# Gate and up products over three PSUM banks, all small tasks over the two score banks

## The diff under test

The two banks of `g` and `u` and the bank `ob` are dealt anew: `g` and `u` products take three banks in turn (`up_of`), and what was in `ob` joins the tasks of `sm` in one rotation over the two banks `sm0`, `sm1` (`SHARE`). Each of the two banks has its own pair of semaphores. A `g` or `u` product now waits for the reader of the product three before it. Copies and transposes that were ordered by the single bank get waits of their own. The places of a number of tasks are moved too.

```diff
-HEAD = {'mx': (0.1, 0.43, 0.75), 'st': (0.15, 0.222, 0.7), 'mask': 0.82}
-PACKED_HEAD = {'mx': (0.1, 0.28, 0.75), 'st': (0.179, 0.2, 0.6), 'mask': 0.92}
-GROUP = {'mn': (-0.22, -0.15, 0.02, 0.14), 'mT': 0.42, 'pv': 0.05, 'ot': 0.67, 'on': 0.99}
-PACKED_GROUP = {'mn': (-0.22, -0.2, -0.182, 0.19), 'mT': 0.42, 'pv': 0.1, 'ot': 0.57, 'on': 1.19}
+HEAD = {'mx': (0.1, 0.43, 0.75), 'st': (0.15, 0.689, 0.7), 'mask': 0.82}
+PACKED_HEAD = {'mx': (0.1, 0.275, 0.75), 'st': (0.179, 0.544, 0.6), 'mask': 0.92}
+GROUP = {'mn': (-0.22, -0.15, 0.02, 0.14), 'mT': 0.42, 'pv': 0.05, 'ot': 0.587, 'on': 0.68}
+PACKED_GROUP = {'mn': (-0.22, -0.2, -0.182, 0.19), 'mT': 0.447, 'pv': 0.1, 'ot': 0.57, 'on': 0.721}
...
-TAIL = {... 'router': 4.4, 'tk': 4.4, 'coefT': 0.6}
-PACKED_TAIL = {... 'router': 4.091, 'tk': 4.091, 'coefT': 0.8}
+TAIL = {... 'router': 4.4, 'tk': 4.4, 'coefT': 0.372}
+PACKED_TAIL = {... 'router': 3.798, 'tk': 4.091, 'coefT': 0.8}
...
-MOE_EVEN = {'u': 0.513, 'a': 0.25, 'b': 0.763, 'd': 2.813, 'h': 1.6}
-MOE_ODD = {'u': 0.65, 'a': 0.15, 'b': 0.658, 'd': 2.95, 'h': 0.9, 'hi': 1.9, 'lo': 2.0}
-FINISH = {'fin': 1.95, 'finT': 2.45, 'ln': (2.45, 2.5, 2.75), 'finx': (3.3, 3.6, 3.9, 4.2)}
+MOE_EVEN = {'u': 0.513, 'a': 0.25, 'b': 0.707, 'd': 2.671, 'h': 1.6}
+MOE_ODD = {'u': 0.65, 'a': 0.247, 'b': 0.658, 'd': 3.047, 'h': 0.997, 'hi': 1.997, 'lo': 2.0}
+FINISH = {'fin': 1.731, 'finT': 2.45, 'ln': (2.45, 2.5, 2.75), 'finx': (3.3, 3.6, 3.9, 4.2)}
...
-STEADY_ARGS = (-55.75, -46.0, 2, -64.5, (-59.15, -52.9, -49.4, -47.4, 0.3), -10.25, 0.27)
+STEADY_ARGS = (-55.75, -46.0, 2, -64.553, (-59.15, -52.9, -49.4, -47.4, 0.3), -10.303, 0.271)
...
+SHARE = BANK_SM + BANK_O
...
-        acc, pg, pu, ob = bank("acc"), bank("pg"), bank("pu"), bank("ob")
+        acc = bank("acc")
+        up_bank = bank("up0"), bank("up1"), bank("up2")
...
+        def bank_of(seg, task):
+
+            return seg.nth(SHARE, task) % 2
+
+        def after_bank(eng, seg, signals, task):
+
+            n = seg.nth(SHARE, task) if task else 0
+            if n:
+                eng.wait_ge(signals[n % 2], (n + 1) // 2)
+
+        def up_of(seg, task):
+
+            return up_bank[seg.nth(("g", "u"), task) % 3]
+
+        def up_free(eng, seg, task):
+
+            n = seg.nth(("g", "u"), task)
+            if n > 3:
+                kind, *unit = seg.up_tasks[n - 4]
+                after(eng, seg, *((a_done, ("a",), ("a", *unit)) if kind == "g" else (b_done, ("b",), ("b", *unit))))
...
-                    if kind in BANK_SM:
-                        bank_free(pe, seg, sm_free, BANK_SM, task, banks=2)
-                        sm = sm_of(seg, task)
-                    if kind in BANK_O:
-                        bank_free(pe, seg, ob_free, BANK_O, task)
+                    if kind in SHARE:
+                        b = bank_of(seg, task)
+                        if seg.nth(SHARE, task) > 2:
+                            pe.wait_ge(free[b], (seg.nth(SHARE, task) - 1) // 2)
+                        sm = ob = sm_bank[b]
...
-                        bank_free(pe, seg, a_done, ("g",), task)
+                        up_free(pe, seg, task)
...
-                        bank_free(pe, seg, b_done, ("u",), task)
+                        up_free(pe, seg, task)
```

More of the change, by code:

```diff
@@ L191, in __init__ @@
         self.numbers = {}
-        for kinds in (BANK_SM, BANK_O, LN, ("q", "k")) + tuple((k,) for k in {t[0] for t in tasks}):
+        self.up_tasks = [t for t in tasks if t[0] in ("g", "u")]
+        for kinds in (SHARE, LN, ("q", "k"), ("g", "u")) + tuple((k,) for k in {t[0] for t in tasks}):
             here = [t for t in tasks if t[0] in kinds]
@@ L303, in build @@
         xtok_in = sem("xtok_in")
-        sm_full, sm_free = sem("sm_full"), sem("sm_free")
-        ob_full, ob_free = sem("ob_full"), sem("ob_free")
+        full = sem("full0"), sem("full1")
+        free = sem("free0"), sem("free1")
         part1_done = sem("part1_done")
@@ L408, in tasks @@
                     if kind == "ld":
-                        after(sp, seg, sm_full, BANK_SM, ("v", n - 1, 0))
+                        after_bank(sp, seg, full, ("v", n - 1, 0))
                         sp.dma_start(xT_sb[:, :], xT[n]).then_inc(x_in, 16)
@@ L450, in tasks @@
                     if kind == "mT":
-                        after(sp, seg, sm_free, BANK_SM, (kind, n, i))
+                        after_bank(sp, seg, free, (kind, n, i))
                         dst = q_stack[QK_ROWS:QK_ROWS + PARTS, HG * i % RING:HG * i % RING + HG, :]
@@ L456, in tasks @@
                     if kind == "coefT":
-                        after(sp, seg, ob_free, BANK_O, task)
+                        after_bank(sp, seg, free, task)
                         sp.dma_start(coef_dram[par], coef_T[:, :]).then_inc(coef_stored, 16)
@@ L516, in tasks @@
                         w = wq_sb if kind == "q" else wk_sb
-                        pe.matmul(sm[:, :], w[:, :], xT_sb[:, :], start=True, stop=True).then_inc(sm_full, 1)
+                        pe.matmul(sm[:, :], w[:, :], xT_sb[:, :], start=True, stop=True).then_inc(full[bank_of(seg, task)], 1)
                     if kind == "v":
@@ L521, in tasks @@
                                            start=True, stop=True)
-                        mm.then_inc(sm_full, 1)
+                        mm.then_inc(full[bank_of(seg, task)], 1)
                     if kind == "mx":
@@ L555, in tasks @@
                         after(pe, seg, probs_ready, ("mask",), ("mask", n, HG * i + HG - 1))
-                        after(pe, seg, sm_free, BANK_SM, ("v", n, 0))
+                        after_bank(pe, seg, free, ("v", n, 0))
                         for kb in range(NT):
@@ L569, in tasks @@
                             after(pe, seg, acc_free, ("fin",), ("fin", n, 0))
+                        if kind == "ot":
+                            after_bank(pe, seg, free, ("pv", n, i))
+                        if kind == "attT":
+                            after_bank(pe, seg, free, ("ot", n, GROUPS - 1))
                         for t in range(NT):
@@ L573, in tasks @@
                             mm = pe.transpose(ob[:, t * P:(t + 1) * P], src, id_sb[:, :])
-                        mm.then_inc(ob_full, 1)
+                        mm.then_inc(full[bank_of(seg, task)], 1)
                     if kind == "oproj" or kind == "router":
+                        after_bank(pe, seg, free, ("attT" if kind == "oproj" else "x1T", n, 0))
                         lhs, rhs, wide = (ev, wo_sb, D) if kind == "oproj" else (x1T, rw_sb, E)
@@ L631, in tasks @@
                     if kind in ("q", "k"):
-                        after(act, seg, sm_full, BANK_SM, task)
+                        after_bank(act, seg, full, task)
                         after(act, seg, parts_stored, ("q", "k"), ("k", n - 1, 0), 16 * PARTS)
-                        act.activation(qk_parts[:, kind == "k", 0, :], sm_of(seg, task)[:, :], ACT.Copy)\
+                        act.activation(qk_parts[:, kind == "k", 0, :], sm_bank[bank_of(seg, task)][:, :], ACT.Copy)\
                             .then_inc(part1_done, 1)
@@ L645, in tasks @@
                             before = ("pv", n, h // HG - 1) if h else ("pv", n - 1, GROUPS - 1)
-                            after(act, seg, ob_full, BANK_O, before)
+                            after_bank(act, seg, full, before)
                         wide = sum(S - kb * P for kb in ST_PARTS[part])
@@ L651, in tasks @@
                     if kind in ("pv", "attT"):
-                        after(act, seg, ob_full, BANK_O, task)
-                        act.activation(ev[:, :], ob[:, :], ACT.Copy).then_inc(ob_free, 1)
+                        after_bank(act, seg, full, task)
+                        after_bank(act, seg, full, seg.last(("ot", "oproj", "finT"), task))
+                        act.activation(ev[:, :], ob[:, :], ACT.Copy).then_inc(free[bank_of(seg, task)], 1)
                     if kind == "x1T":
-                        after(act, seg, ob_full, BANK_O, task)
+                        after_bank(act, seg, full, task)
                         after(act, seg, coef_stored, ("coefT",), ("coefT", n - 1, 0), 16)
@@ L662, in tasks @@
                     if kind == "router":
-                        after(act, seg, ob_full, BANK_O, task)
+                        after_bank(act, seg, full, task)
                         act.activation(th[:, :, :].rearrange("p t e -> p (t e)"), ob[:, 0:NT * E], ACT.Tanh,
-                                       scale=0.5).then_inc(ob_free, 1)
+                                       scale=0.5).then_inc(free[bank_of(seg, task)], 1)
                     if kind == "coefT":
-                        after(act, seg, ob_full, BANK_O, task)
-                        act.activation(coef_T[:, :], ob[0:E, :], ACT.Copy).then_inc(ob_free, 1)
+                        after_bank(act, seg, full, task)
+                        act.activation(coef_T[:, :], ob[0:E, :], ACT.Copy).then_inc(free[bank_of(seg, task)], 1)
```

(33 more changed lines are left out.)

44 lines of the change are left out of this document (23 added, 21 removed).

## What the kernel has to compute

```python
# x: (8, 512, 128); 16 heads of 8; 64 experts of width 64, 8 chosen per token; one shared expert of width 128
def attn(x):
    q, k, v = (split_heads(x @ W.T) for W in (Wq, Wk, Wv))
    scores = where(causal, q @ k.T * 8 ** -0.5, -inf)
    return merge_heads(softmax(scores) @ v) @ Wo.T

def ffn(x):
    coef = route(x)          # sigmoid(x @ router.T), 4 of 8 groups, top 8, normalised, * 2.5
    g = einsum('th,ehi->tei', x, Wg)
    u = einsum('th,ehi->tei', x, Wu)
    moe = einsum('tei,eih->th', silu(g) * u * coef[:, :, None], Wd)
    return moe + (silu(x @ SWg) * (x @ SWu)) @ SWd

x = layernorm(x + attn(x))
x = layernorm(x + ffn(x))
```

## Baseline

| | |
|---|---|
| median of 3 runs | 1030.04 us |
| profiled execution, its own time | 1028.34 us |
| span of the profile | 1026.3 us |
| mean granted TensorE clock | 0.985 |
| TensorE matmul busy | 958.7 us (93%) |
| TensorE weight load busy | 576.6 us (56%) |
| VectorE busy | 810.6 us (79%) |
| ScalarE busy | 463.4 us (45%) |
| GpSimd busy | 623.0 us (61%) |

### Profiler output for the unedited kernel

The page is one execution under the profiler, slowest core; times in us unless marked ns, Lnnn a source line. Parts: engine busy times, 40 slices in busy tenths (PEclk is TensorE's granted clock), DMA queues, the critical chain, the costliest instruction groups (busy, mean ns, idle before and its releaser), DMA issues.

```text
span 1026.3 us, 16151 instructions
## 1 busy us (share of the span) xinstructions
PE 958.7 (93%) x5014; PEld 576.6 (56%) x5014; DVE 810.6 (79%) x2438; ACT 463.4 (45%) x882; POOL 623.0 (61%) x666
## 2 busy tenths in 40 slices
PE   5799989999999899999999999999999999988996
PEld 2344456665666556665566555665566556655553
DVE  5666767799978997799977997789977986587554
ACT  2344445445444445444444444454444445433332
POOL 2432227674776557675676657765676567766774
PEclk8699999999999999999999999999999999999999
DMA  8441053323633254323623244322633322322331
GB/s 296 133 148 59 27 169 128 116 83 101 199 106 116 87 164 134 116 79 99 206 98 115 95 141 148 128 74 80 215 91 118 103 94 90 97 87 90 102 112 63
DMA packets 63077, 120.79 MB, mean 118 GB/s; under 512 B 7056, under 2 KB 34576, under 8 KB 62608
## 3 DMA queue, kind: packets, MB, share of 16 engines
q1 hardware_dynamic: 62992, 119.76, 36.3%
HBM read 97.32 MB, written 22.02 MB: 116 GB/s over the span
## 4 chain that ended last, share of the span: by engine, by line
PE 59%; DVE 30%; issue 5%; DMA 2%; POOL 2%; ACT 1%; SPq 0%; POOLq 0%; DVEq 0%
PE acc L614 7%; DVE max_out L912 6%; PE sm L531 6%; DVE hid L985 5%; PE st L549 5%; PE pg L490 5%; PE ob L561 4%; PE pu L490 4%; DVE hid L976 4%; PE pg L492 4%; PE pg L491 4%; PE pu L492 4%; PE pu L491 4%; PE acc L486 3%; PE acc L604 2%
## 5 line engine op out<-in xcount | busy, mean ns | idle before, releaser
L728 POOL TENSOR_TENSOR hid<-hid,coef_b 128x512 f32<-128x512 f32 x255 | 329.8, 1293 | 193.0 <-DVE hid L985 155.9
L677 ACT ACTIVATE hid<-pg 128x512 f32<-128x512 f32 x264 | 157.8, 598 | 363.8 <-PE pg L492 363.2
L912 DVE CUSTOM_DVE_ANT_0 max_out<-sm,causal_sb 128x128 bf16<-128x128 f32 (+3 forms) x512 | 236.7, 483 | 97.0 <-PE sm L531 95.5
L976 DVE SCALAR_TENSOR_TENSOR hid<-hid,pg 128x512 f32<-128x512 f32 x264 | 180.1, 682 | 84.3 <-ACT hid L677 84.3
L732 POOL TENSOR_TENSOR hid_lo<-hid,hid_hi 128x512 fp32r<-128x512 f32 x127 | 163.5, 1287 | 76.0 <-ACT hid_hi L684 74.7
L649 ACT ACTIVATE probs<-st 128x512 f32<-128x512 f32 (+1 forms) x384 | 187.6, 526 | 34.5 <-PE st L549 33.0
L985 DVE TENSOR_TENSOR hid<-hid,pu 128x512 f32<-128x512 f32 x256 | 174.4, 681 | 9.3 <-PE pu L492 5.3
L490 PE MATMUL pg<-x_hi,wg_hi 128*128 128x512 f32 x256 | 144.1, 563 | 16.9 <-DVE hid L976 16.8
L531 PE MATMUL sm<-k_stack,q_stack 72*128 72x128 bf16 (+3 forms) x512 | 138.4, 311 | 13.5 <-DMA k_stack<-k_rows_dram 9.1
L714 POOL TENSOR_SCALAR_AFFINE_SELECT probs<-probs 128x256 f32<-128x256 f32 x256 | 102.3, 424 | 75.3 <-ACT probs L649 74.9
L490 PE MATMUL pu<-x_hi,wu_hi 128*128 128x512 f32 x256 | 125.1, 488 | 10.5 <-DVE hid L985 10.4
(11 more groups left out here) (134 smaller groups left out, 1271.4 us busy)
## 6 DMA issues: line engine op xcount, KB each, us to landing
coef_b<-coef_dram SPq DMA_DIRECT2D x128, 512.0 KB, 3.9
q_rows_dram<-qk_parts SPq DMA_DIRECT2D x24, 384.0 KB, 3.3
k_rows_dram<-qk_parts SPq DMA_DIRECT2D x24, 384.0 KB, 3.6
q_stack<-q_rows_dram SPq DMA_DIRECT2D x64, 144.0 KB
k_stack<-k_rows_dram SPq DMA_DIRECT2D x64, 144.0 KB
xT_sb<-in_xT SPq DMA_DIRECT2D x8, 256.0 KB, 3.9
y<-in_x SPq DMA_DIRECT2D x8, 256.0 KB, 4.5
out<-out_sb SPq DMA_DIRECT2D x8, 256.0 KB, 2.7
```

The lines of the kernel that those rows point to most:

```text
L728: pool.tensor_tensor(hid[:, i % 3, :], hid[:, i % 3, :], coef_b[:, half % 2, j, :], ALU.mult)\
L912: last = dve.tensor_tensor_reduce(out=max_out[:, seg.nth(BANK_SM, task) % 2, col:col + wide], in0=sm_of(seg, task)[:, col:col + wide], in1 ...
L976: dve.scalar_tensor_tensor(hid[:, i % 3, :], hid[:, i % 3, :], 1.0, pg[:, :], ALU.add, ALU.mult).then_inc(a_done, 1)
```

## Expected

TensorE was taken to set the pace, so only its stops could yield time: minus 20 us before gate and up products, plus 8 us for sharing banks, net minus 12 us to 1018 us, 8 times in 10 between 1003 and 1033.

## On the chip

New time over old: 0.9972, so close to no change.

The kernel takes 1025.6 us (median of 17 runs, 1022.07 to 1029.21) against 1028.4 us for the kernel before, run beside it (17 runs). The ratio is 0.9972, with a 95% interval of 0.9958 to 0.9985: faster, by 2.8 us, where 12 us were forecast. The profiled execution took 1027.42 us, near the upper end of these runs.

A forecast was written before the change was run, and what follows sets the result against it.

The forecast's parts named there:

- TensorE sets the pace, time can come out only where it stands: Steady stretch: TensorE busy about 191 to 194 of every 200 us, VectorE 159 to 176; only TensorE's stops can yield time.
- The stops before gate and up products, two thirds of 31 us gone: TensorE's waits for the previous `a` and `b`, 27.2 us plus 4 us more; two thirds go: minus 20 us.
- hidden cost: At stops before gate and up: the next product starts later, about 0.1 us times 41 stops, 4 us more.
- A price of 8 us in all, for small tasks that wait for each other's bank: Shared score banks: a seventh of 112 tasks waits 0.54 us, 9 us; with moved order, taken as plus 8 us.
- The order of VectorE's tasks is moved so that the banks come free soon: VectorE's order: named, with values no longer waiting for one bank, where 9 us of price is taken as 8 us.
- The strongest way to the other side, 1044 us by score banks freed late: In-order VectorE releases score banks late: 0.3 us for each of 112 tasks, 34 against 20 us; slower by over 0.2%: 0.19.
- VectorE too full to keep up: VectorE runs in order and remains rather full, so only two thirds of 31 us before gate and up were let go.
- The granted clock, named only as full in the steady stretch: Steady stretch: TensorE's busy time was read at full granted clock; no term of the forecast was given to the clock.

## Afterwards

### Why the kernel became faster by 3 us and not by 12

**Main cause.** Three banks in turn took TensorE's stops before gate and up products away, and as much time as was shown there came back as other stops, four fifths of it before tasks that wait for data and not for a bank. In the steady stretch of 790 us (140 to 930 us) the stops before gate and up fell from 25.6 to 5.5 us; all others rose from 6.4 to 31.7 us, of them 13.9 us (3.6 us before) at the transpose that waits for four small dependent VectorE operations on the row maxima. With that one wait taken out (the transpose reads the previous group's parts) the changed kernel took 1012.88 us, 1.17% less; the old kernel with the same edit took 1023.47 us, 0.40% less. So that chain is worth about 12 us now and 4 us before, and the difference, 8 us, is most of what is missing; without the chain's wait in either kernel the change gives 10.6 us. It takes the banks and the moved places together to bring these stops: the new banks alone show 3.7 us of them, the new places alone 5.0 us.

**TensorE sets the pace, time can come out only where it stands: not contradicted, but the stops shown do not add up to the time.** The steady stretch lasts 792.2 us before and 792.4 us after, with 32.0 and 37.2 us of stops shown. With the new banks at the old places it lasts 781.4 us with 29.3 us: 11 us shorter for 3 us less of stops. Part of the time lies in what a stop costs beside its idle time and in stops too short to be shown (last section); the rest stays open.

**The stops before gate and up products, two thirds of 31 us gone: right for what is shown.** Over the whole run they fell from 27.2 to 5.7 us, by 21.5 us; 20 us were forecast, 4 us of hidden cost included.

**A price of 8 us in all, for small tasks that wait for each other's bank: this is the step that failed.** For the banks its size was fair. Stops for the reader of a shared bank rose from 0.9 to 5.8 us in the steady stretch, and were 8.1 us with the new banks at the old places. With the chain's wait taken out of the changed kernel, a bank stop of 5.2 us came to light at the router's product that the chain had covered. Stops for data were charged nothing, without a reason, and they rose from 5.2 to 25.9 us. So the whole price was put at 8 us where the shown stops other than those before gate and up rose by 25 us. A stop before a gate product had also covered a chain that ran on VectorE at the same time. Once the stop is gone, TensorE can arrive at that chain's user earlier, and stand there. No row of waits of the old kernel shows this, since a wait is put down to the task that stands first; what shows it is the timeline, where the chain ends 0.2 to 0.7 us ahead of most of its transposes. Two kernels that differ only in the sharing, with the new places and one bank each for gate and up, took 1089.78 us with it and 1087.58 us without, 0.1%; but there over 40 us of stops before gate products cover the small tasks, so this pair does not settle the price of the sharing.

**"The order of VectorE's tasks is moved so that the banks come free soon", taken as help: wrong.** The new banks with only the two moves that the sharing needs (and a small one in the prologue) took 1019.25 us, ratio 0.9919 (0.9904 to 0.9933); with all the moved places it is 0.9972. So the banks are worth 8 us and the other moves cost 5 us of it. The moved places were not read for what they do to TensorE's order: with the old banks they cost 61 us (1087.58 us), and the down products' move alone 33 us (1060.77 us), with 34.4 us of stops before gate products where it was 16.8 us. That a gate product then stands ahead of an odd down product, and comes to its bank before VectorE has read it, is argued from the order. Which place puts the chain's stops into the changed kernel isn't settled. Not the down products' alone: put back, they left 15.7 us of these stops, and the kernel took 1036.91 us.

**The strongest way to the other side, 1044 us by score banks freed late: did not come.** Score products waited 8.3 us for their bank's reader over the whole run, where it was 3.8 us.

**VectorE too full to keep up, named as the reason why a third of the stops stays: not what holds the changed kernel.** With 71 us less VectorE work (row maxima over a part of each row) it fell only to 1020.71 us, and its stops for the maximum's parts stayed, 15.5 us. The old kernel fell to 1010.35 us by the same cut. A full VectorE queue explains the stops of the old kernel better than those of the new one.

**The granted clock, named only as full in the steady stretch.** The mean granted clock of the changed kernel's 17 runs was 0.982 in the median, that of 27 runs of the old kernel 0.985, and among the 17 a clock 0.001 lower went with about 1 us more. In the changed kernel's trace the clock was 0.83 from 460 to 470 us and 1.00 in the 10 us on either side: for a few microseconds products started 0.43 us apart, at the lower of the two levels, 1.2 GHz. TensorE had stood 0.91, 0.27 and 1.23 us within the 6 us before. Some of the missing time may be this, and some of the 12 us that came out with the chain's wait, as those runs had 0.984 to 0.988. That the stops bring the lower clock is not shown.

### What to carry to other kernels

The stops that a buffer causes are not the gain that another buffer brings, which is often less: here 27 us of stops and 8 us. Look in the timeline for what else was running while the engine stood, and how long ahead of its user it ended. A chain that ends a few tenths of a microsecond ahead of its user can be the next stop. A change of buffers and a change of order should be timed apart; here they were +61 us and -65 us in one pairing, and -8 us for the banks alone and +5 us for the places behind them. Where a comparison finds no price, see first whether a larger stop covers it in both kernels. And where work is placed between a producer and its user to cover a chain, count the covering work on the user's engine against the chain's length before moving any of it.

### What was not expected of the hardware

A VectorE operation on 128 x 16 values took 1.22 us where the median of its 32 runs is 0.176 us. It sits in the chain that now stops TensorE (in 7 of its 19 stops, the 0.4 us ones), and it ends with an operation of GpSimd. This is how its group looks in the kernel after (ns, min/median/max):

```profile
L909 DVE SCALAR_TENSOR_TENSOR max_rest<-row_max,max_parts x32: 174/176/2232, 35.7 to 859.1; 128x16 f32<-128x16 f32 x32
```

And this is GpSimd in the same kernel, in the same microseconds, the operation of 1.22 us being the one from 398.57 to 399.79 us:

```profile
397.22 1.28 POOL L712 TENSOR_TENSOR hid_lo<-hid,hid_hi 128x512 fp32r<-128x512 f32 x1
398.47 1.29 POOL L708 TENSOR_TENSOR hid<-hid,coef_b 128x512 f32<-128x512 f32 x1
```

The first operation of the chain (L906, 0.38 us) ends at 398.54 us, GpSimd's first at 398.50 us; the second (L909) ends at 399.79 us, GpSimd's second at 399.76 us. The kernel before shows the same pair, ending at 397.77 and 397.75 us, and at 399.03 and 399.00 us. By the Trainium skill, "SBUF — State Buffer", section "SBUF: two separate sides", VectorE and GpSimd share a pair of ports that one instruction holds until it is over, and a VectorE operation with two inputs in SBUF is among those that need it, against a GpSimd operation that reads SBUF. The trace agrees for L909, which has two such inputs, with the ends 0.03 us apart. By this reading about 1 us of this 2.5 us chain is time for GpSimd, an estimate (1.22 less 0.18 us). The largest stops have the like in another operation, the cast to bf16. Before, it took 0.17 us and GpSimd did nothing; after, 0.99 us, and it ends at 457.80 us, GpSimd's operation at 457.76 us:

```profile
456.59 0.17 DVE L933 CAST max_parts<-max_rest 128x16 bf16<-128x16 f32 x1
```

```profile
456.81 0.99 DVE L913 CAST max_parts<-max_rest 128x16 bf16<-128x16 f32 x1
456.48 1.28 POOL L712 TENSOR_TENSOR hid_lo<-hid,hid_hi 128x512 fp32r<-128x512 f32 x1 [1.03 <-ACT hid_hi L666]
```

That is 0.8 us of each of the six 1.2 us stops, some 5 us in all. GpSimd's operation starts at 457.52 us in the kernel before and at 456.48 us after, so what VectorE's small operations meet there has changed as well. No run took GpSimd's work away, so its part in the time is argued from these ends alone.

A stop costs TensorE more than the idle time shown. In the kernel with the new places on the old banks:

```profile
402.07 0.39 PE L492 MATMUL pu<-x_hi,wu_lo 128*128 128x512 f32 x1
402.78 0.50 PE L490 MATMUL pg<-x_hi,wg_hi 128*128 128x512 f32 x1 [0.31 <-DVE hid L976]
403.11 0.40 PE L491 MATMUL pg<-x_lo,wg_hi 128*128 128x512 f32 x1
```

The stop is shown as 0.31 us. But a flowing product starts 0.235 us after the one before it; here the gaps are 0.71 and 0.33 us, together 0.57 us more than two flowing ones. The Trainium skill, "TensorE: Matmul & The Clock Gate", section "Step-by-step: what each phase is for", says that the drain of one matmul overlaps the fill of the next; after a stop nothing is there to overlap, and the trace agrees with 0.26 us on top of what is shown. A stop shorter than the modelled drain, about 0.16 us (0.395 - 0.235), shows no idle time at all, and with the new banks at the old places seven transposes of the maximum's parts started 0.52 to 0.54 us after the product ahead of them, where 0.33 us is usual, with none shown. The steady stretch of the kernel with the new places on the old banks was 50.7 us longer than before, with only 24 us more of stops shown; 28 more stops at 0.26 us give 7 us of the rest, and whether short unseen stops make up what is left stays open.

Over the 17 runs of the changed kernel the span went with the mean granted clock, from 1020.3 us at 0.985 to 1027.5 us at 0.979. Differences between two single profiles of a few microseconds, such as the 0.6 us between the spans of the two kernels' profiles (1026.3 and 1025.7 us), are within that.
